# Router logits from eight more columns of the graph's matmuls, and routing one step earlier

### What is the reference?

```python
x = x + _L0_gnn_ref(_layernorm(x, axis=-1), adj, ...)
x = x + _L0_ffn_ref(_layernorm(x, axis=-1), ...)
x = x + _L1_gnn_ref(_layernorm(x, axis=-1), adj, ...)
x = x + _L1_ffn_ref(_layernorm(x, axis=-1), ...)

# graph of layer 0 (the attention of the source is not used for the output)
h = x @ W_w.T + W_b
h_prime = leaky_relu(adj @ h, 0.2)
coeff = sigmoid(concat([x, h_prime]) @ gate_w.T + gate_b)
out = coeff * x + (1 - coeff) * h_prime
# graph of layer 1
h = adj @ (seq @ W.T + b);  out = where(h > 0, h, alpha * h)
# experts of either layer: 8 experts, hidden size 256, then 512
logits = xn @ Wr + br            # layer 0: of the normalised, scaled input
logits = xt @ Wr + br            # layer 1: of its input before the second norm
top2 = top_k(logits, 2);  w = softmax over the two
y = sum over the two of  w * (gelu(norm(x) @ W1[e] + b1[e]) @ W2[e] + b2[e])
```

### What was edited?

The transposes of z (`t2`), their copies (`t2_evac`) and the matmuls of the logits (`logits`) are gone. Eight columns of router weights, with the mean over the features taken out of them, stand beside the weights of `h_rows` and beside the identity of `hp_rows`; the latter is a full matmul in layer 1 too, where it was a transpose. VectorE puts the logits together from both products, the gate and the rates of the norms (`route_0`, `route_1`, parts of `combine` and `gate`). `route_1` and `rows` of batch b-1 now run in step b, where that batch has its second norm; before they ran in step b+1. Its ranks and `route_2` come at the beginning of step b+1, ahead of `combine`. The last batch's `route_2`, its rows and the last tables are written among the first tiles of the experts. The copy of x (`keep`) is gone, and x has a ring of four buffers instead of two and two copies. The norm of layer 1's batch 1 is computed in layer 0's expert stage.

```diff
-NEXT_HI, NEXT_B1, NEXT_LN = 32, 46, 62
+NEXT_HI, NEXT_B1, NEXT_LN = 36, 50, (62, 67)
+XRING, BESIDE = 4, 3
...
+        WX = (D + 1 + E, D + E)
+        wtx, idx_w, biasx = ([sb(f"{n}{l}", [P, WX[l]]) for l in range(2)] for n in ("wtx", "idw", "biasx"))
...
 # loads
             def load_rows(l, b):
-                y, j = LY[l], b % 2
-                if b >= 2:
-                    sp.wait_ge(y.kept, b - 1)
+                y, j = LY[l], b % XRING
+                if b >= XRING:
+                    sp.wait_ge(y.cmb, CMB_ALL[l] * (b - XRING + 1))
...
 # ScalarE, graph
                 for b in range(NB):
-                    if b >= 2:
-                        high_parts(l, b - 2)
-                        t2_evac(l, b - 2)
                     if b >= 1:
                         if l == 0:
                             gate_exp(b - 1)
                         if b < NB - 1:
                             ln1(l, b + 1)
-                    if b >= 2:
-                        routing_exp(l, b - 2)
-                    if 1 <= b < NB - 1:
-                        keep(l, (b + 1) % 2)
                     acc_evac(l, b, 0)
                     if b < NB - 1:
                         t1_evac(l, b + 1)
+                    if b >= 1:
+                        ln2(l, b - 1)
+                        high_parts(l, b - 1)
                     acc_evac(l, b, 1)
                     if b >= 1:
-                        ln2(l, b - 1)
...
+                        routing_exp(l, b - 1)
...
 # TensorE, graph
                     for t in range(a, b):
-                        ins = pe.matmul(hb[g % 2][:, (t - a) * (D + 1):(t - a) * (D + 1) + w.shape[1]],
+                        ins = pe.matmul(hb[g % 2][:, (t - a) * WX[l]:(t - a + 1) * WX[l]],
                                         n1T[:, t * P:t * P + P], w, start=True, stop=True)
...
-                            ins = pe.transpose(pb[g % 2][:, o:o + D], hT[:, t * P:t * P + P], ident)
+                        ins = pe.matmul(pb[g % 2][:, (t - a) * WX[l]:(t - a + 1) * WX[l]], hT[:, t * P:t * P + P],
+                                        idx_w[l][:, :], start=True, stop=True)
...
+                    if b >= 2:
+                        ranks(l, b - 2)
                     if b >= 1:
                         hp_rows(l, b - 1, (0, 1))
-                    go(2, 3)
-                    if b >= 2:
-                        t2(l, b - 2)
+                    go(2, 4)
                     if b >= 1:
                         hp_rows(l, b - 1, (2,))
-                    go(3, 5)
-                    if b >= 2:
-                        logits(l, b - 2, False)
-                    go(5, 11)
+                    go(4, 11)
                     if b < NB - 1:
                         t1(l, b + 1)
-                    if b >= 2:
-                        ranks(l, b - 2, False)
                     go(11, 13)
...
 # VectorE
+                def route_0(n):
+
+                    r1.begin(n)
+                    yield from r1.link(tt_(lgp[:, :, :], router(n % 2), bc(ka[:, :], E), ALU.mult))
+                    yield from r1.link(tt_(lgb[:, :, :], lgb[:, :, :], bc(kb[:, :], E), ALU.mult))
+                    yield from r1.link(tt_(lgp[:, :, :], lgp[:, :, :], lgb[:, :, :], ALU.add))
+
                 def route_1(n):
...
+                    dve.wait_ge(y.nrm, NRM_ALL[l] * (n + 4))
+                    br = br0f[:, :] if l == 0 else col("br1")
+                    yield from r1.link(tt_(lg[:, :, :], lgp[:, :, :], bc(ln_r[:, 1 + l, :], E), ALU.mult))
+                    yield from r1.link(tt_(lg[:, :, :], lg[:, :, :], bt(br, T), ALU.add))
...
                 for b in range(NB):
...
+                    first, second = b < NB - 2, b >= 1
+                    if second:
                         hT_evac(b - 1, 1)
+                    if b >= 2:
+                        write(route_2(b - 2))
+                    if second:
                         combine(b - 1, (0, 1))
-                    if b < NB - 2:
+                    if first:
                         write(stats_1(l, b + 2))
-                    if b >= 1:
+                    if second:
                         combine(b - 1, (2,))
                         if l == 0:
                             write(gate(b - 1))
                         cmb.sync()
                         cmb.end()
-                    first, second, third = b < NB - 2, b >= 1, b >= 2
-                    write(*([route_1(b - 2)] if third else []), *([stats_2(b - 1)] if second else []))
+                        write(stats_2(b - 1), *([route_0(b - 1)] if l == 0 else []))
                     hT_evac(b, 0)
...
-                    beside = [route_2(b - 2), rows(b - 2)] if third else []
-                    if b < NB - 1:
-                        beside.append(h_evac(b + 1))
-                    if b - 2 == EARLY_B - 1:
-                        beside.append(first_tables(l))
-                    write(*([norms(y, b + 2, first, second, nrm[l])] if first or second else []), chain(*beside))
+                    if first or second:
+                        write(norms(y, b + 2, first, second, nrm[l]))
+                    write(*([route_1(b - 1)] if second else []), *([h_evac(b + 1)] if b < NB - 1 else []),
+                          *([first_tables(l)] if b - 2 == EARLY_B - 1 else []))
+                    if second:
+                        write(rows(b - 1))
...
+                return route_2(last), rows(last)
...
 # VectorE, experts
                 z_evac(0)
+                write(ranked)
...
+                    for _ in range(BESIDE):
+                        next(beside, None)
...
             for l in range(2):
-                graph(l)
-                write(last_tables(l))
-                experts(l)
+                ranked, sent_rows = graph(l)
+                experts(l, ranked, chain(sent_rows, last_tables(l)))
```

More of the change, by code:

```diff
@@ L74 @@
 NRM_RATE = tuple(10 + 3 * NEWTON + k for k in (0, 1))
-NRM_ALL = (NRM_RATE[0], NRM_RATE[1] + 2)
-CMB_GROUP, CMB_USED, CMB_ALL = (3, 1), (9, 3), (9 + 2 + T, 3)
-R1_LOGITS, R1_GAP, R1_ALL = 1, (9, 10), (14, 15)
+NRM_ALL = tuple(k + 1 for k in NRM_RATE)
+CMB_GROUP, CMB_USED, CMB_ALL = (4, 3), (12, 7), (12 + 4 + T, 7)
+R1_GAP, R1_ALL = (13, 10), (18, 15)
 R2_BASE, R2_ALL = 6, 10
 ZL_ALL = 4
-NPREP = 13
+NPREP = 18
+NPREP_ALL = NPREP + 8
 def moe_gnn(nc, x, adj, params, w1_0, w2_0, w1_1, w2_1, out):
@@ L121, in moe_gnn @@
         zrb = sb("zrb", [P, ZRING, HALVES, ROW])
-        xin = [sb(f"xin{i}", [P, T, D]) for i in range(2)]
-        xc = [sb(f"xc{i}", [P, T, D]) for i in range(2)]
+        xin = [sb(f"xin{i}", [P, T, D]) for i in range(XRING)]
         yin = sb("yin", [P, T, TOPK, D])
@@ L128, in moe_gnn @@
         n1T, hT = sb("n1T", [P, NODES]), sb("hT", [P, NODES])
-        h = [sb(f"h{i}", [P, T, D + 1]) for i in range(2)]
+        h = [sb(f"h{i}", [P, T, WX[0]]) for i in range(2)]
         hpc = sb("hpc", [P, 2, 512])
@@ L212, in __init__ @@
                 s = lambda n: sem(f"l{l}_{n}")
-                self.x_in = [s("x_in0"), s("x_in1")]
+                self.x_in = [s(f"x_in{i}") for i in range(XRING)]
                 self.adj_in = [[s(f"adj_in{i}{c}") for c in range(4)] for i in range(2)]
@@ L217, in __init__ @@
                 self.r1, self.r2, self.zl = s("r1"), s("r2"), s("zl")
[L218 to L220 removed]
+                self.norm = [s("norm1"), s("norm2")]
+                self.t1_ready, self.t1_done = s("t1_ready"), s("t1_done")
                 self.h_ready, self.h_done, self.acc_ready, self.acc_done = (
@@ L421, in experts @@
                             x3_all_stored(0)
-                            load_rows(1, 0)
-                        if k == 3:
-                            load_rows(1, 1)
+                        if 0 <= k < 2 * XRING - 2 and k % 2 == 1:
+                            load_rows(1, k // 2)
                         if i in (CLEAR + ZRING, CLEAR + ZRING + 1):
@@ L617, in experts @@
                         weight_hi(1, E // 2 + (i - NEXT_HI) // 2, (i - NEXT_HI) % 2)
-                    if l == 0 and i == NEXT_LN:
-                        ln1(1, 0)
+                    if l == 0 and i in NEXT_LN:
+                        ln1(1, NEXT_LN.index(i))
                 yt(NTILES - 2, e[NTILES - 2])
@@ L691, in hp_rows, with ranks @@
                     for t in range(a, c):
[L692 to L696, removed]
-                            ins = pe.transpose(pb[g % 2][:, o:o + D], hT[:, t * P:t * P + P], ident)
-                    ins.then_inc(y.hp_ready, 1)
[L700 to L719, removed]
+                        ins = pe.matmul(pb[g % 2][:, (t - a) * WX[l]:(t - a + 1) * WX[l]], hT[:, t * P:t * P + P],
+                                        idx_w[l][:, :], start=True, stop=True)
+                    ins.then_inc(y.hp_ready, 1)
+            def ranks(l, n):
                 y = LY[l]
                 pe.wait_ge(y.r1, R1_ALL[l] * (n + 1))
-                if last:
```

(60 more changed lines are left out.)

110 lines of the change are left out of this document (60 added, 50 removed).

### What did one profiled run look like?

The page is one execution under the profiler, slowest core; times in us unless marked ns, Lnnn a source line. Parts: engine busy times, 40 slices in busy tenths (PEclk is TensorE's granted clock), DMA queues, the critical chain, the costliest instruction groups (busy, mean ns, idle before and its releaser), DMA issues.

```text
span 919.1 us, 18083 instructions
## 1 busy us (share of the span) xinstructions
PE 738.6 (80%) x5122; PEld 547.9 (60%) x5122; DVE 717.1 (78%) x2274; ACT 454.1 (49%) x1031; POOL 575.9 (63%) x544
## 2 busy tenths in 40 slices
PE   3999999973767788948779999984498999999940
PEld 2556665542545667736345555544397999999830
DVE  5478888887857777977477888676797999999983
ACT  5345555323435454645426555543265666666620
POOL 0003777777777777777200677777787788878871
PEclk9999999975879999988799999995599999999985
DMA  9676887351135777752678897724114454536636
GB/s 353 242 303 225 294 296 278 130 162 53 47 111 142 198 206 239 214 150 84 262 268 309 312 339 292 256 76 142 45 42 135 129 159 135 153 91 194 205 119 259
DMA packets 97901, 175.74 MB, mean 191 GB/s; under 512 B 14288, under 2 KB 60368, under 8 KB 97808
## 3 DMA queue, kind: packets, MB, share of 16 engines
q1 hardware_dynamic: 79376, 134.71, 44.2%
q0 software_dynamic: 17280, 35.69, 11.2%
q10 hardware_dynamic: 1152, 4.19, 1.1%
HBM read 122.30 MB, written 52.23 MB: 190 GB/s over the span
## 4 chain that ended last, share of the span: by engine, by line
POOL 36%; PE 28%; issue 13%; DVE 11%; DMA 6%; ACT 5%; SPq 0%; POOLq 0%; ACTq 0%; DVEq 0%
POOL yq L1330 25%; PE bank L676 15%; POOL zq L1319 11%; ACT z L459 3%; PE bank L660 3%; PE bank L716 2%; PE bank L645 2%; DMA yin<-yq 2%; DMA yq<-adj,zrb 1%; PE bank L706 1%; ACT n L459 1%; PE bank L739 1%; DVE xin L981 1%; DMA zrb<-zq 1%; PE bank L830 1%
## 5 line engine op out<-in xcount | busy, mean ns | idle before, releaser
L1319 POOL DMA_INDIRECT zq<-zrow,idx x256 | 262.2, 1024 | 238.0 <-DVE tid L1115 160.5
L676 PE MATMUL bank<-adj,h 128*128 128x512 f32 x512 | 242.3, 610 | 1.1 <-DVE h L1013 1.1
L594 ACT ACTIVATE adj<-bank,b1tab 128x256 f32<-128x256 f32 x426 | 170.9, 473 | 130.1 <-PE bank L821 127.4
L821 PE MATMUL bank<-adj,w1mem 128*128 128x256 f16 x1278 | 170.5, 281 | 23.4 <-DVE adj L1258 23.4
L1330 POOL DMA_INDIRECT yq<-adj,zrb x144 | 159.1, 1105 | 43.9 <-issue 43.0
L1330 POOL DMA_INDIRECT yq<-dif,zrb x140 | 154.4, 1103 | 42.7 <-issue 41.2
L830 PE MATMUL bank<-adj,w2mem 128*128 128x256 f16 x1278 | 165.7, 276 | 0.3 <-DVE adj L1267 0.2
L821 PEld LDWEIGHTS bank<-adj,w1mem 128*128 x1278 | 121.7, 101 | 38.5 <-issue 24.1
L676 PEld LDWEIGHTS bank<-adj,h 128*128 128x128 f32 x512 | 92.8, 195 | 86.2 <-issue 77.8
L1267 DVE TENSOR_TENSOR adj<-adj 128x512 f16<-128x512 f32 (+1 forms) x142 | 136.9, 964 | 4.9
L830 PEld LDWEIGHTS bank<-adj,w2mem 128*128 x1278 | 126.0, 99 | 15.4 <-issue 0.7
(11 more groups left out here) (191 smaller groups left out, 895.1 us busy)
## 6 DMA issues: line engine op xcount, KB each, us to landing
adj<-in_adj_dram SPq DMA_DIRECT2D x60, 1024.0 KB, 10.1
zrb<-zq SPq DMA_DIRECT2D x142, 130.0 KB, 2.4
yin<-yq SPq DMA_DIRECT2D x18, 512.0 KB, 4.9
xs<-x SPq DMA_DIRECT2D x16, 512.0 KB, 7.2
xin<-xs SPq DMA_DIRECT2D x10, 512.0 KB, 5.7
adj<-yq SPq DMA_DIRECT2D x10, 512.0 KB, 4.9
xin<-in_x_dram SPq DMA_DIRECT2D x8, 512.0 KB, 5.2
zq<-zrow,idx POOLq DMA_INDIRECT x256, 3.3
```

Source lines behind the costliest of these rows:

```text
L594: ins = act.activation(stage[l].h32[k][:, 256 * c:256 * c + 256], hid_ps[k][c // 2][:, 256 * (c % 2):256 * (c % 2) + 256], ACT.Gelu, bias= ...
L676: ins = pe.matmul(acc[hf][:, :], h[j][:, t, 0:D], adjs[(b + l) % 2][:, t, 512 * hf:512 * hf + 512], start=(t == 0), stop=(t == T - 1))
L821: ins = pe.matmul(o, w1q[l][:, ds(e, 1), w, c * P:c * P + P], zTe[k][:, 256 * v:256 * v + 256], start=(n == 0), stop=(n == 2))
L1319: pool.indirect_dma_start(out=zq[l], out_offset=bass.IndirectOffsetOnAxis(ap=idx[b % 2][:, t, k:k + 1], axis=0), in_=zrow[b % 2][:, t, k, ...
```

### How long did it take before?

| | |
|---|---|
| median of three runs | 921.25 us |
| the profiled execution | 920.91 us, span 919.1 us |
| busy share of the span | PE 80%, DVE 78%, POOL 63%, ACT 49% |
| chain that ended last | POOL 36%, PE 28%, issue 13%, DVE 11%, DMA 6%, ACT 5% |
| first send of rows in layer 0 | 82.5 us |
| last piece in the chain of a send of rows, layer 1 | starts at 684.97 us |
| first piece in the chain of a send back, layer 1 | starts at 686.24 us |
| DMA share of its engines, 500 to 550 us (graph of layer 1) | 0.88 |

### Did it help?

Run time went down by 0.69%.

The changed kernel takes 915.81 us, the median of six runs (914.26 to 917.73), against 922.1 us before it in the same session (six runs, 919.53 to 924.95). The ratio is 0.9931 with a 95% interval of 0.9908 to 0.9954: faster, by 0.7% (0.5 to 0.9%). The forecast was 884 us, within 862 to 908.

What follows compares the result with a forecast made beforehand. The prediction took TensorE to bound the graph steps and GpSimd's sends the stretch after them. Gains of 16 + 12 + 4 + 7 = 39 us, less 2 us for router columns, gave 884 us, range 862 to 908 us.

Steps and rivals of the forecast that it cites:

- the expected 37: Whole kernel: the predicted gain in us, 39 us of summed terms less 2 us for preparing the router columns.
- the forecast's sum: Whole kernel: 16 + 12 + 4 + 7 = 39 us gained, less 2 us, so 884 us.
- 7 us gained: Graph steps: near zero gained in layer 0's steps, some 7 us over layer 1's.
- In the graph steps TensorE sets the pace: Graph steps: TensorE is the bound, busy 21.39 of 21.75 us in layer 0 and 20.64 of 21.57 in layer 1.
- VectorE can't: steps of 21 to 22.5 us in layer 0 and 20 to 21.5 us in layer 1: Graph steps: TensorE alone could step in about 19 us, but VectorE's busy time, new operations and lost overlap prevent it.
- the two additions: VectorE in the graph steps: about 1.3 and 0.8 us of small operations, and an estimated 2 us of lost overlap.
- Positions come about 11 us earlier: Graph steps: positions come near the beginning of step b+1 instead of after its middle, about 11 us earlier.
- Some 5 us more, as the last batches no longer wait for a tail: 16 us in each layer: After the graph: no tail of transposes and logits, some 5 us; 16 us a layer, perhaps only 12 in layer 1.
- The norm of layer 1's batch 1 moved into the experts gives about 4 us: Change of layers: computing this norm in layer 0's experts gives about 4 us.
- The strongest way to the other side: steps of some 24 us: 16 graph steps: VectorE's serial chains and waits for ScalarE cost 2.3 us a step, 37 us, ending at 925; slower 0.06.
- Less 2 us for preparing the router columns: Whole kernel: preparing the router columns costs 2 us, taken off the sum of gains.

### Why was the prediction wrong?

The forecast was 884 us with steps near their old length; measured were 915.81 us, a ratio of 0.9931 (0.9908 to 0.9954). The direction was right, the size was not: some 6 us of the expected 37.

**The main cause.** The change sends each batch's rows some 12 us earlier, and the graph steps, which it made 1.3 us longer in layer 0 (23.10 for 21.76 us) and 2.2 us longer in layer 1 (23.82 for 21.63 us), take most of that back: from the first batch's sends to the last batch's it is 7.0 us more in layer 0 (159.7 for 152.7 us) and 12.8 us more in layer 1 (163.0 for 150.2 us). Together that is 20 us lost where the forecast's sum had 7 us gained, 27 of the 31 us that are missing. What a step's length is worth was measured: steps 0.66 us longer in both layers, by three more dependent operations in VectorE's norms, cost 10.5 us, and steps 1.55 us shorter in layer 1 alone, by an order of ScalarE's that no longer made VectorE wait 2.5 us, gave 9.4 us (7 us by the two ratios to the kernel before).

In layer 0 the step is VectorE's own sequence, which grew from 19.4 to 22.9 us; its waits for other engines fell only from 2.35 to 0.27 us, so next to nothing else is left in the step of 23.1 us. The parts that give the batch its routing (`rows`, which writes its rows for the experts, `route_2`, which places them, and the norms) ran in turns with one another, and now run one behind the other. With `route_2` put back beside the norms the steps at TensorE's full clock took 22.07 and 22.43 us, 0.7 to 1.0 us less. Written in turns with the first sums instead, it gave back 0.3 and 0.5 us a step, and nothing in the whole that can be measured. How the rest of the 3.5 us divides between lost overlap and new operations was read from the timelines only. TensorE's clock did not set this step: with the second half of the aggregated rows handed to it earlier its busy time fell by 1.2 us and its clock stayed at 1.00, and the step, 23.3 us, got no shorter.

**"In the graph steps TensorE sets the pace."** This is the step of the prediction that failed first. It rested on TensorE being busy 21.39 of 21.75 us. But with 0.63 us of dependent operations added to VectorE's norms in the kernel before, the steps grew by 0.63 and 0.56 us and the kernel by 9.8 us, although VectorE had 2.8 us of idle time a step. TensorE's wait of 0.4 us for the normalised rows, known ahead but read as a small loss, grew to 0.9 us: the sign of a ring that closes over VectorE, ScalarE and TensorE. A share of 98% busy did not say who set the pace. The Trainium skill, page "Perfetto Trace Analysis", section "Tensor Engine Instruction (MATMUL, LD_WEIGHTS)", says that the end of a matmul in the profile is an estimate from its size, so that TensorE's busy time is a model. The run with the longer norms agrees in so far as the busy time was no proof of a bound.

**"VectorE can't: steps of 21 to 22.5 us in layer 0 and 20 to 21.5 us in layer 1."** This is the term of the sum that was mis-sized, plus 7 us for the steps where it measured minus 20. In layer 0 the two additions were about right, 1.3 us of new operations and 2 us of lost overlap against 3.5 us measured. But they were put on 18.96 us, VectorE's busy time, where its sequence was 19.4 us, as the gaps in which a dependent operation waits for the one before it don't count as busy, and nothing was put for the wait that stays, 0.27 us. Even so they give 22.3 us, over the old 21.75, which was then counted as near zero. In layer 1 the same sum gives 20.7 us; measured are 23.8, of which 21.3 us are sequence and 2.5 us a wait for ScalarE that the sum put at nothing. ScalarE's next norm waits there for the end of VectorE's sums and stands, with 3.2 us, ahead of the copy that VectorE needs. Without that order the mean step fell to 22.27 us and the kernel to 906.46 us. It would have fallen further, to the 21.5 us of every second step, but in the others TensorE's lower clock, which the longer wait had hidden, cost 1.5 us.

**"Positions come about 11 us earlier."** Right: the first send of layer 0 came at 70.19 instead of 82.45 us. With the positions put back beside the norms, and all else of the change kept, the first send came 11.4 us later in layer 0 and, counted from the last send back, 12.6 us later in layer 1, and the kernel took 932.69 us, 1.2% above the kernel before. So the early positions are what makes the change faster, by 16.9 us between the two medians; some of that is TensorE's lower clock and VectorE's wait for it in that run, 1.1 and 2.6 us in two of its steps.

**"Some 5 us more, as the last batches no longer wait for a tail: 16 us in each layer."** From the last batch's first send to the first send back it took 23.3 us for 22.4 in layer 0 and 24.8 us for 27.1 in layer 1, so 2.3 us were gained in one layer and none in the other. In all the first send back came 4.3 us earlier in layer 0 and 6.9 us in layer 1. GpSimd, which was to run through, waited 3.1 us for positions before the last batch but one of layer 0; before the change it waited for none from 192.15 us on.

**"The norm of layer 1's batch 1 moved into the experts gives about 4 us."** It gave more at its place and cost about as much at another, which the sum put at nothing. From the last send back to layer 1's first send the time fell by 20.4 us (67.5 to 47.0); with the positions late it was 59.6 us, so 12.6 us of that are the positions and 7.9 us the moved norm and the rest of the change there. But layer 0's sends back took 7.4 us longer, 191.4 for 184.0 us, and 191 to 195 us in every run with the change against 184.0 us in both without. Up to tile 60 of 71 the sends back kept their lead of 5 us; by tile 66 they were 3 us late. The timelines of ScalarE and of GpSimd of the changed kernel show it at tile 67 (GpSimd's sends run some tiles behind):

```profile
427.12 3.18 ACT L471 ACTIVATE n<-xin,ln_m,ln_r 128x128 f32<-128x128 f32 x8 [7.73 <-DVE ln_m L890]
```

```profile
423.08 0.96 POOL L1331 DMA_INDIRECT yq<-adj,zrb  x1 [0.30 <-issue]
429.36 0.96 POOL L1331 DMA_INDIRECT yq<-adj,zrb  x1 [5.32 <-DVE adj L1273]
```

VectorE left the tiles from 419.48 to 427.08 us for that norm, ScalarE idled 7.73 us and then normalised for 3.18 us, and GpSimd ran dry for 5.32 us. In the kernel before, one norm of the same kind took VectorE from 401.40 to 409.23 us, and GpSimd, with a backlog of tiles, sent on with its usual gaps of 0.30 us. That the second norm is the whole of the 7.4 us was read from the traces and not tried alone.

**"The strongest way to the other side: steps of some 24 us."** Its mechanism, VectorE's serial chains and their waits for ScalarE, is what the runs show; the forecast gave a slower kernel a chance of 0.06. The steps came out at 23.8 us in layer 1 and 23.1 us in layer 0, and left 6 us of the gain.

**"Less 2 us for preparing the router columns."** Not seen: the first aggregating matmul starts at 21.55 us, where it started at 21.28 us.

### What carries over to other kernels?

An engine at 98% busy need not set the pace: before relieving it, look whether it still waits anywhere in the loop, however little, and what for, and test the other engine with a few more dependent operations. Such a test shows that the operations lie on the loop's ring, and not that their engine is the whole of it. Look at steps one by one, as a mean can hide two kinds. Write down a chain's length from start to start, and not by its busy time, and count what its partner in the interleaving hid; moving one half of a pair away leaves the other half's gaps unfilled. Work that is sent earlier is a one-time lead, while a longer step is paid once per step.

### What did the runs show of the hardware?

On VectorE, dependent operations of 8 or 16 elements a partition started 0.20 to 0.21 us apart for the most part (norms alone, 125.71 to 129.47 us), and independent ones next to each other 0.07 to 0.09 us apart (the pairs at 125.71 and 125.80, 126.56 and 126.64), with 0.17 to 0.20 us recorded for each. The Trainium skill, page "VectorE: DVE Perf Modes", section "The DRAIN you can't avoid", reports eight copies that took the same 13.88 us with a semaphore after each and with one after the last alone. Those copies are far longer; for the small operations of this kernel the trace differs, by 0.12 us an operation, and the measurement decides.

TensorE's mean granted clock was 0.63 from 113 to 115 us and 0.52 from 115 to 117 us of the changed kernel, mostly its lower level of 1.2 GHz, after waits of 0.75 and 1.57 us with little work between them, and it was back at 1.00 from 117 us; two aggregating matmuls at 115.54 us took 2.58 us instead of 1.88. It did so in some steps and not in others with the same waits: in the same kernel TensorE waited 0.75 and 1.57 us up to 90.87 us, and its clock stayed at 1.00. What the lower clock costs depends on who waits for TensorE. In layer 0 of the changed kernel it cost nothing, as steps with it and without it both took 23.13 us. Where VectorE's part was shorter it cost more than 1 us a step: 22.07 and 22.43 us without it against 23.58 and 23.52 us with it, with `route_2` beside the norms again, and 21.50 and 21.51 us against 23.09 and 22.96 us in layer 1, where ScalarE's norm was no longer held back.
